# Graph network with experts: how count spans are opened, how the column one-hots are compared, how counts by destination are laid out, and where expert 0's low halves and the low-weight passes stand

## The diff under test

1. In the count stage TensorE no longer opens a window's accumulator with a matmul against zeros; the first one-hot product of the window opens it. Every window has at least two steps of four chunks.
2. The four comparisons that make the column one-hots of a step become one, on 4 x 125 elements, against column numbers held as 16-bit floats.
3. The counts by destination lie in memory by the tile that stores them: a store is one piece of 5000 bytes for each partition, and a load is ten pieces of 500 bytes for each. It was the other way round.
4. The constant columns behind h are written by GpSimd at the end of the dense stage, not at the start of attention.
5. Expert 0's low halves of the gate and up weights are made by VectorE behind the barrier, the first part ahead of the low half of the first block and two parts behind it.
6. The expert's up product does its passes with the high weights first, for gate and for up, and then waits for the low weights and does the passes with them.

```diff
@@ count stage, TensorE and VectorE @@
-                pe.matmul(bank[:, 0:WQ], zeros[:, :], iota[:, :], start=True, stop=False)
-                with pe.Fori(begin, end, STEP):
+
+                def chunks(opening):
                     quarter = pe.snap(pe.snap(done) & (RING - STEP))
                     columns, rows = hot_column[:, bass.ds(quarter, STEP), :], hot_row[:, bass.ds(quarter, STEP), :]
                     pe.wait_ge(hot_ready, pe.snap(done) + STEP)
                     for h in range(STEP):
                         pe.matmul(bank[0:P, 0:WQ], columns[:, h, 0:P], rows[:, h, :],
-                                  start=False, stop=False).then_inc(hot_free, 1)
+                                  start=opening and h == 0, stop=False).then_inc(hot_free, 1)
                     pe.reg_add(done, done, STEP)
-                pe.matmul(bank[:, 0:CLOSE], zeros[:, :], iota[:, 0:CLOSE], start=False, stop=True).then_inc(counted_ready, 1)
+
+                chunks(True)
+                with pe.Fori(pe.snap(begin + STEP), end, STEP):
+                    chunks(False)
+                pe.matmul(bank[0:P, 0:CLOSE], zeros[:, 0:P], iota[:, 0:CLOSE], start=False, stop=True).then_inc(counted_ready, 1)
...
+                    S = [128, STEP, P]
+                    dve.tensor_tensor(columns[:, :, 0:P], iota[:, 0:P].unsqueeze(1).broadcast_to(S), of_column.unsqueeze(2).broadcast_to(S), ALU.is_equal)
                     for h in range(STEP):
-                        dve.tensor_scalar(columns[:, h, 0:P], iota[:, 0:P], of_column[:, h:h + 1], None, ALU.is_equal)
                         dve.tensor_scalar(rows[:, h, :], iota[:, :], of_row[:, h:h + 1], None, ALU.is_equal).then_inc(hot_ready, 1)
...
-            then(dve.tensor_scalar(after[:, :], first[:, :], 1.0, None, ALU.add))
+            then(dve.tensor_scalar(after[:, :], first[:, :], float(STEP + 1), None, ALU.add))
@@ counts by destination: store, and load in attention (the load of tile 0 likewise) @@
-                move_rows(sp, counts_by_dst[:, :, bass.ds(t, 1), :].rearrange("t d o s -> d (t o) s"),
+                move_rows(sp, counts_by_dst[bass.ds(t, 1), :, :, :].rearrange("o d t s -> (o d) t s"),
...
-                move_rows(sp, counts[u][:, :, :], counts_by_dst[bass.ds(t, 1), :, :, :].rearrange("o d k s -> (o d) k s"), counts_loaded[u])
+                move_rows(sp, counts[u][:, :, :], counts_by_dst[:, :, bass.ds(t, 1), :].rearrange("k d o s -> d (k o) s"), counts_loaded[u])
@@ the constant columns: end of the dense stage's GpSimd program, out of attention's @@
+        if self.result == "scores":
+
+            for c, sign in enumerate((1.0, -1.0)):
+                pool.memset(self.d.gh[0:P, :, D + c:D + c + 1].bitcast(F32), sign)
+            pool.memset(self.d.gl[0:P, :, D:DG].bitcast(F32), 0.0)
...
-                pool.memset(gh[0:P, :, D + c:D + c + 1].bitcast(F32), sign).then_inc(made, 1)
-            pool.memset(gl[0:P, :, D:DG].bitcast(F32), 0.0).then_inc(made, 1)
-            pool.wait_ge(made, 11)
+            pool.wait_ge(made, 8)
...
         def _(pe):
 
-            pe.wait_ge(made, 11)
@@ expert 0's low halves: out of attention's VectorE program, into the experts' @@
-            for p in range(3):
-                low_half(p)
             dve.wait_ge(shared, 1)
...
-            dve.sem_inc(w_ready, 4)
+            def first_ups(p):
+                ks, side = slice(*PIECES[p][0]), buffers.FIRST_SIDE
+                return dve.tensor_tensor(up_w[:, side, 1, ks, :], up_raw[:, ks, :], up_w[:, side, 0, ks, :].bitcast(F32), ALU.subtract)
+
             dve.memset(hidden[:, HID:HK * 128], 0.0).then_inc(once_dve, 1)
             dve.memset(zeros[:, :], 0.0).then_inc(once_dve, 1)
             dve.memset(ht[:, :, :, :].bitcast(F32), 0.0).then_inc(ht_ready, 1)
+            first_ups(0)
             xt_part(0)
+            first_ups(1)
+            first_ups(2).then_inc(w_ready, 4)
@@ the experts' up product @@
-                pe.wait_ge(w_ready, begun * 4)
+                halves = pe.snap(begun * 4)
+                pe.wait_ge(w_high, halves)
                 pe.wait_ge(xt_ready, i + 1)
                 pe.wait_ge(hidden_ready, i)
-                for out, c0, done in ((gate_ps, 0, gate_done), (up_ps, HID, up_done)):
+                of = lambda part, k, c0: up_w[:, bass.ds(side, 1), part, k, c0:c0 + HID].rearrange("p o n -> p (o n)")
+                outs = ((gate_ps, 0, gate_done), (up_ps, HID, up_done))
+                for out, c0, done in outs:
                     for k in range(K):
-                        high, low = (up_w[:, bass.ds(side, 1), part, k, c0:c0 + HID].rearrange("p o n -> p (o n)") for part in range(2))
-                        pe.matmul(out[:, :], xt[:, 0, k, :], high, start=k == 0, stop=False)
-                        pe.matmul(out[:, :], xt[:, 0, k, :], low, start=False, stop=False)
-                        ins = pe.matmul(out[:, :], xt[:, 1, k, :], high, start=False, stop=k == K - 1)
+                        pe.matmul(out[:, :], xt[:, 0, k, :], of(0, k, c0), start=k == 0, stop=False)
+                        pe.matmul(out[:, :], xt[:, 1, k, :], of(0, k, c0), start=False, stop=False)
+                pe.wait_ge(w_ready, halves)
+                for out, c0, done in outs:
+                    for k in range(K):
+                        ins = pe.matmul(out[:, :], xt[:, 0, k, :], of(1, k, c0), start=False, stop=k == K - 1)
                     ins.then_inc(done, 1)
```

More of the change, by code:

```diff
@@ L563, in sync @@
             sp.wait_ge(self.w.low, K)
-            move_rows(sp, self.first_edges.counts[:, :, :], self.counts_by_dst[0:1, :, :, :].rearrange("o d k s -> (o d) k s"),
+            move_rows(sp, self.first_edges.counts[:, :, :], self.counts_by_dst[:, :, 0:1, :].rearrange("k d o s -> d (k o) s"),
                       self.first_edges.counts_loaded)
@@ L989 @@
 RING = 16
-COLUMNS = CHUNKS + STEP
+COLUMNS = CHUNKS + 2 * STEP
 NONE = 2047
@@ L1027, in count_project_phase @@
         row_no = local("row_no", [128, COLUMNS])
-        column_no = local("column_no", [128, COLUMNS])
+        column_no = local("column_no", [128, COLUMNS], F16)
+        local.at += 2 * COLUMNS + 32 - 2 * COLUMNS % 32
         bounds = local("bounds", [1, WINDOWS], I32)
@@ L1130, in window_of @@
         def window_of(eng, v, q):
-            w = eng.value_load(bounds[0:1, bass.ds(q * 5 + v, 1)], min_val=256, max_val=CHUNKS * 256 + CHUNKS - 1)
+            w = eng.value_load(bounds[0:1, bass.ds(q * 5 + v, 1)], min_val=256, max_val=(CHUNKS + STEP) * 256 + CHUNKS - 1)
             return w & 255, w >> 8
@@ L2131, in _ @@
             edge_low(1, 1)
-            dve.wait_ge(made, 11)
+            dve.wait_ge(made, 8)
             n = [0]
@@ L2195, in rank_in_expert @@
                                   place_no[:, :].unsqueeze(1).broadcast_to(S), ALU.is_equal).then_inc(at_ready, 1)
[L2197 to L2202, removed]
             dve.wait_ge(once, 48)
@@ L2537, in expert @@
                         split(e + 1, 1 - side, 3)
+            act.sem_inc(w_high, 4)
             xt_part(0)
@@ L2553, in split @@
                 ups, downs = PIECES[p]
-                dve.wait_ge(w_high, 4 * e + (p - 3))
+                dve.wait_ge(w_high, 4 * e + (p + 1))
                 if ups:
```

## The computation

```python
x = x + sage(layernorm(x))        # two layers: h @ W_self + (segment_sum(h[src], dst) / degree) @ W_neigh + b
x = x + ffn(layernorm(x))         # complex linear layer, weight unfolded from two tensor trains
h = layernorm(x) @ W              # graph attention
al, ar = h @ a[0, :d], h @ a[0, d:]
e = exp(-leaky_relu(al[src] + ar[dst], 0.1))
h = segment_sum(e[:, None] * h[dst], src) / (segment_sum(e, src)[:, None] + 1e-5)
x = x + elu(h)
n = rmsnorm(layernorm(x)) * norm_w    # 8 experts, the best 2 for each node
for e in range(8):
    gate, up = split(n @ gate_up_weight[e].T)     # 352 columns each
    moe += combine[:, e, None] * ((silu(gate) * up) @ down_weight[e].T)
x = x + alpha * moe
```

## Where the time went without the edit

| what | value |
|---|---|
| median of 3 runs | 1592.74 us |
| the profiled execution's own time | 1592.77 us |
| its span in the profile | 1590.8 us |
| TensorE matmul (PE) busy | 1491.6 us, 94% |
| VectorE (DVE) busy | 652.5 us, 41% |
| ScalarE (ACT) busy | 435.5 us, 27% |
| GpSimd (POOL) busy | 411.8 us, 26% |
| DMA packets | 66380, of them under 512 B 20853 |
| data moved | 225.99 MB, 142 GB/s mean |
| TensorE's mean granted clock | 0.968 of full |

### One profiled run, no edit

One profiled execution on the slowest core, in us unless ns is written; L12 is line 12 of the kernel. 1 busy time (PEld: TensorE's weight loads), 2 busy tenths in 40 slices (PEclk: granted clock), 3 DMA queues, 4 the chain that ended last, 5 costly groups with the idle time before them and its releaser, 6 DMA issues. The chain is left out here.

```text
span 1590.8 us, 24351 instructions
## 1 busy us (share of the span) xinstructions
PE 1491.6 (94%) x7523; PEld 1261.8 (79%) x7524; DVE 652.5 (41%) x1351; ACT 435.5 (27%) x678; POOL 411.8 (26%) x524
## 2 busy tenths in 40 slices
PE   4999999999999999999999999899984999979995
PEld 3677777777888877777788888899983999979995
DVE  8777741000231320001644756565557425452411
ACT  3222231000221210000210321345552546452321
POOL 1000001111137842222322000245331234333322
PEclk9999999999999999999999999999985999989998
DMA  5444476334384475443632410344453748675333
GB/s 177 126 141 140 128 240 196 97 99 128 113 266 169 144 229 161 134 140 124 207 105 78 134 42 23 87 126 116 124 185 108 232 110 266 189 221 138 83 85 73
DMA packets 66380, 225.99 MB, mean 142 GB/s; under 512 B 20853, under 2 KB 21705, under 8 KB 64155
## 3 DMA queue, kind: packets, MB, share of 16 engines
q1 hardware_dynamic: 48084, 159.37, 31.9%
q0 software_dynamic: 9856, 35.66, 9.4%
q10 hardware_dynamic: 8388, 30.29, 5.9%
HBM read 148.36 MB, written 76.93 MB: 142 GB/s over the span
## 5 line engine op out<-in xcount | busy, mean ns | idle before, releaser
L874 PE MATMUL dense_own<-wh,dense_xt 128*125 128x512 f32 x480 | 192.0, 400 | 0.0
L875 PE MATMUL dense_own<-wl,dense_xt 128*125 128x512 f32 x480 | 189.7, 395 | 0.0
L876 PE MATMUL dense_own<-wh,dense_xt 128*125 128x512 f32 x480 | 189.6, 395 | 0.0
L367 DVE TENSOR_TENSOR dense_y<-dense_own,dense_mean 125x512 f32<-125x512 f32 x40 | 25.9, 686 | 322.4 <-PE dense_own L410 302.7
L408 PE MATMUL dense_own<-wh,dense_xt 128*125 128x512 f32 x320 | 127.2, 397 | 3.0 <-DVE wl L199 3.0
L410 PE MATMUL dense_own<-wh,dense_xt 128*125 128x512 f32 x320 | 126.6, 396 | 0.0
L409 PE MATMUL dense_own<-wl,dense_xt 128*125 128x512 f32 x320 | 126.4, 395 | 0.0
L876 PEld LDWEIGHTS dense_own<-wh,dense_xt 128*125 128x125 f32 x480 | 89.0, 185 | 22.9
L874 PEld LDWEIGHTS dense_own<-wh,dense_xt 128*125 128x125 f32 x480 | 88.9, 185 | 21.8
L875 PEld LDWEIGHTS dense_own<-wl,dense_xt 128*125 128x125 f32 x480 | 89.1, 186 | 21.5
L332 ACT ACTIVATE dense_mean<-dense_agg,const_dinv 125x512 f32<-125x512 f32 x36 | 22.8, 684 | 303.2 <-PE dense_agg L402 297.7
(11 more groups left out here) (350 smaller groups left out, 3544.4 us busy)
## 6 DMA issues: line engine op xcount, KB each, us to landing
dense_xt<-xt SPq DMA_DIRECT2D x20, 1000.0 KB, 5.7
expert_up_raw<-in_gate_up_t SPq DMA_DIRECT2D x16, 1056.0 KB, 5.2
xt<-neigh_xt SPq DMA_DIRECT2D x10, 1000.0 KB, 5.9
xt<-dense_xt SPq DMA_DIRECT2D x10, 1000.0 KB, 4.3
dense_x<-x SPq DMA_DIRECT2D x20, 448.0 KB
const_raw<-in_w_self ACTq DMA_DIRECT2D x16, 512.0 KB, 7.5
expert_down_raw<-in_down_t SPq DMA_DIRECT2D x16, 512.0 KB, 6.0
expert_up_raw<-in_gate_up_t SPq DMA_DIRECT2D x8, 704.0 KB
```

Source lines behind the costliest of these rows:

```text
L367: dve.tensor_tensor(d.y[:, j * H:(j + 1) * H], d.own[u][j][0:P, :], d.mean[j][:, :], ALU.add).then_inc(self.y_ready, 1)
L874: pe.matmul(d.own[u][j][0:P, :], d.xt[u][:, 0, k, :], d.wh[:, k, cols], start=k == 0, stop=False)
L875: pe.matmul(d.own[u][j][0:P, :], d.xt[u][:, 0, k, :], d.wl[:, k, cols], start=False, stop=False)
L876: return pe.matmul(d.own[u][j][0:P, :], d.xt[u][:, 1, k, :], d.wh[:, k, cols], start=False, stop=k == K - 1)
```

## Forecast, written ahead of the run

The prediction took TensorE (94% busy) to bound nearly the whole program; savings of 3.5 + 0.8 + 4.5 + 3.4 = 12.2 us took 1592.7 to 1580.5 us, in the range 1575.5 to 1586.

## On the chip

The kernel now needs 0.96% less time.

The changed kernel took 1578.6 us (median of 4 runs, 1577.44 to 1579.92); the kernel before took 1593.07 us beside it (4 runs, 1591.2 to 1594.71). The ratio is 0.9904, with a 95% interval of 0.9891 to 0.9917: 15.3 us less by the ratio, 14.5 by the medians. The prediction had 12.2 us less, 1580.5 us in a range of 1575.5 to 1586.

A forecast was written before the change was run, and what follows sets the result against it.

The forecast's parts named there:

- The count stage: Count stage: dropping the 25 opening matmuls, with one comparison for four shortening VectorE's step only slightly, was to save 3.5 us.
- the openings: Count stage: 25 opening matmuls against zeros, worth at most 6.3 us; some stood in front of waits, so 3.5 us counted.
- one comparison of 500 elements for four of 125: Count stage, column one-hots: claimed to shorten VectorE's step only slightly; no time of its own in the sum.
- The barrier: Into the experts: without VectorE's low halves (6.16 us) ahead of the barrier about 5 us go, 4.5 us net.
- The later loads of expert 1's weights: Behind the barrier into the experts: expert 1's weights load a few microseconds later, counted within the 4.5 us net.
- the token gathers: Barrier into the experts: without the low halves it waits for these gathers, issued until about 1213 us.
- The expert with one block: TensorE's 9.37 us wait for the next expert's low halves: with low passes last it starts about 3.4 us sooner.
- Attention's start: TensorE's first matmul waits for a memset, the barrier left just before; of 5.08 us only about 0.8 goes.
- The way to the other side: Attention: counts read in 500-byte pieces might come late, nine tiles waiting 2 us, 18 us lost, 1598.5 us; slower: 0.03.

## Afterwards

### Why the prediction was right, and which term of it was wrong

The kernel went from 1593.07 to 1578.6 us. The main cause is waiting of TensorE that went at three places: in the count stage, 7.8 us shorter, mostly because VectorE has a window's one-hots ready sooner (5.2 us came back with the four small comparisons), at the barrier in front of the experts (5.5 us), and at the expert that has only one block (3.2 us of the experts' 3.6). By the kernels' times, with both edits of the count stage undone 6.1 us came back, and with expert 0's low halves ahead of the barrier again 5.4; with the waits of 3.2 and 0.8 us (attention's start) that the traces show gone, that makes 15.5 us, and the whole was 15.3; the ratios leave each of these times uncertain by 2 to 3 us.

**The count stage, forecast at 3.5 us from the 25 opening matmuls, gave 7.8, and most of it from elsewhere.** This is the step that failed. The prediction priced the openings at most at 6.3 us and let 2.8 of them hide in waits, and it said that one comparison of 500 elements for four of 125 "shortens VectorE's step only slightly". With only the openings put back the stage took 194.9 us instead of 193.9, 1.0 us; with only the four comparisons put back it took 199.1, 5.2 us, and TensorE's waits for the one-hots rose from 9.3 to 12.8 us; with both it took 199.9. So the openings were sized too large and the comparison was left at nothing. How much too large stays open: the 2.8 us hidden in waits are what came out (9.3 us of waits without the openings, 6.5 with them), and against another trace of the changed count stage, at 192.3 us, the openings cost 2.6 us and not 1.0; the two traces differ by TensorE's granted clock from 45 to 60 us, 0.77 and 0.89. The comparison was judged by the pace of a running stream (0.68 us for four, 0.61 for one), where VectorE has time to spare; what counts are the two steps of a window after TensorE has freed a part of the ring, behind which both engines then stand. There the stream of short instructions breaks for 0.22 to 0.26 us, once or twice, and TensorE's second start came 0.6 to 0.9 us later than with the one comparison. Of the stage's 7.8 us, 1.8 are explained by neither edit. The Trainium skill, in "VectorE: DVE Perf Modes", section "The TRN2 errata", says that a latency is exposed between instructions, so that one large operation pays it once and many small ones pay it each time. The traces agree: 125 elements cost 0.17 us from start to start, 500 of the same kind 0.26. The breaks are another thing, and what makes them was not tried.

**The barrier, forecast at 4.5 us net, gave 5.5.** TensorE's wait fell from 8.9 to 3.3 us when the three low halves (6.16 us) left the way to it; with them put back ahead of the barrier it was 8.9 again and the kernel took 1584.11 us. The later loads of expert 1's weights, for which the prediction took half a microsecond off, cost nothing: 336.1 us of experts against 336.3. The prediction had the token gathers hold the barrier from then on; that isn't shown. VectorE's last instruction in front of it ends at 1213.30 us and GpSimd leaves the barrier at 1215.16, 1.9 us later, where it was 1.3 us before, so something other than VectorE may come last now.

**The expert with one block, forecast at 3.4 us, gave 3.2**, from 9.4 to 6.2 us of wait, as the two engines' ends in the trace before said; with the three passes interleaved again it was 9.4. **Attention's start, forecast at 0.8 us, gave 0.8**, from 5.08 to 4.3: a wait's label named a memset, but the barrier ended just before it. No run put these memsets back alone.

**What the prediction didn't see is that one part needs the other.** Moving the low halves behind the barrier alone would have moved most of the wait with them: with the passes interleaved again TensorE stood 6.6 us in front of expert 0's first product instead of 2.6, for two low halves that end 3.6 us after its input is ready, and the kernel took 1586.53 us. The order of the passes doesn't need the move: with the low halves ahead of the barrier the wait at the expert with one block was 6.2 us all the same. So the new order of the passes is worth 7.2 us of waiting in this kernel and not 3.4.

**The way to the other side didn't come.** The prediction's strongest one was that counts read in pieces of 500 bytes would come late, tile by tile, for 18 us. No such wait is in the trace, and with the old layout put back the kernel took 1580.0 us, no difference shown. The Trainium skill, in "DMA: Bandwidth & Descriptors", section "Specifications", asks for 512 bytes or more in a transfer for full rate. The traces bear that out only as busier DMA engines, far from full: over the same 16.5 us of attention a share of 0.51 at 131 GB/s where it was 0.44 before at the same rate, and 0.45 with the old layout put back.

**Part was given back, and the sum had no term for it.** From the dense stage's first product to attention's it took 1.1 us more in all, though attention's start gave 0.8: waits for low halves grew, those of the weights from 3.0 to 4.8 us. That they came no sooner while the stage began earlier is a guess: with both edits of the count stage undone the stage began at 224.5 us, near the 225.7 of before, and this wait was 4.3 us. In the profiled execution attention lost 3.5 us to a deeper dip of TensorE's clock behind a wait of 2.6 us that both kernels have; in another kernel with the same attention code the dip was as shallow as before, so this isn't put down to the change. It may be why the traces differ by 12.5 us and the medians by 14.5.

That the time came out within 1.9 us of the forecast is in part luck: in the count stage the openings were sized too large and the comparison not at all, and what was given back covered some of the rest. At the barrier, at the expert with one block and at attention's start the waits changed by about what was forecast.

### What to carry to other kernels

Judge an edit of a producer by the first batches after its consumer has freed a buffer, timeline in hand, not by its mean or its pace in a running stream: those batches are what the consumer waits for. Work of an engine in front of its own wait costs nothing there (2.8 of the 5.7 us here), so taking it away gains less than its duration until the wait goes as well. When work is moved behind a barrier, order the consumer's passes so that what needs it comes last, or the wait moves along with it.

### What the runs showed of the hardware

- A stream of short VectorE instructions broke for 0.22 to 0.25 us between the first and the second step of a window, in all three windows after 80 us in which TensorE waited for both, and in one of them for 0.26 us inside the first step too. The breaks are put down to issue, in which the profile shows nothing waited for; with one comparison of 500 elements in place of four of 125 there was no break at these places. What in the issue makes them was not tried.
- A comparison of 500 16-bit elements against a tensor took 678 ns, and against one number for each partition 343 ns. The Trainium skill ("VectorE: DVE Perf Modes", section "What auto-detection actually checks") has two elements in a cycle for two-source instructions only if every tensor is 16-bit with a step of one; here one operand stands still along the elements. The duration agrees with one element in a cycle: at the page's 0.96 GHz 500 elements are 521 ns, an estimate, and a fixed part would be the rest. No second size was run.
- TensorE's granted clock behind a short wait varied from trace to trace, between its two levels of 1.2 and 2.4 GHz. The same count stage had 0.77 of the full clock from 45 to 60 us in one trace and 0.89 in another, and took 193.9 and 192.3 us. The same attention code behind a wait of about 2.6 us had 0.90 and 1.00 over two stretches of 16.5 us in one trace and 0.79 and 0.90 in another, 3.5 us apart.
